# Projection and edge work in one block, scalars' residual on ScalarE and TensorE, one late node tile beside the last group

## The diff under test

The first block and the second become one, without the join between them: each engine waits, behind its branch, on semaphores for the constants, the copies and the table's writes. Each of the 13 chunks has an output buffer of its own. In `finish`, GpSimd's two operations per batch go: ScalarE scales and shifts the scalars, and TensorE adds `x` to them while it turns them (two accumulating matmuls against the identity in place of one transpose). The first of the two late node tiles is begun in the step of the last group, with its polynomial between the last two additions into the node rows; a further entry of `complete` tests that the edges allow it. The rows that SyncE fetches go in 11 bundles instead of 10.

```diff
-BUNDLES = SLOTS * TURN - 2
+BUNDLES = SLOTS * TURN - 1
...
+    def begin(self, engine):
+        engine.wait_ge(self.patterns, 5)
+        engine.wait_ge(self.copied, self.tiles)
+        for s in range(2):
+            engine.wait_ge(self.up_out[s], 16 * ((self.chunks + 1 - s) // 2))
     def count(self, engine):
         if engine not in self.counts:
+            engine.wait_ge(self.misfit_made, 1)
             self.counts[engine] = engine.value_load(self.misfit[0:1, 0:1], min_val=0, max_val=P)
...
 def bundle(q):
-    return q * P // BUNDLES, (q + 1) * P // BUNDLES
+    return P // 4 * q // BUNDLES * 4, P // 4 * (q + 1) // BUNDLES * 4
...
+        block = top.enter_context(nc.Block())
         with ExitStack() as ctx:
...
-            up_sb = [sb(f"up_sb{s}", [P, CH, 2, J, C]) for s in range(2)]
+            up_sb = [sb(f"up_sb{k}", [P, len(tiles), 2, J, C]) for k, tiles in enumerate(chunks)]
...
-            block = ctx.enter_context(nc.Block())
...
-                for s in range(2):
-                    sp.wait_ge(up_out[s], 16 * ((len(chunks) + 1 - s) // 2))
...
                 def project(k):
                     s = k % 2
-                    at_least(act, up_out[s], 16 * (k // 2))
...
-        with nc.Block() as block:
-            path = Path(misfit)
+        path = Path(misfit, misfit_made, patterns, copied, up_out, sz)
...
-                if phase == 0 and not (isinstance(m, int) and m < 1):
-                    fetch_rows(m - 1, BUNDLES - 1)
+                if phase < 2 and not (isinstance(m, int) and m < 1):
+                    fetch_rows(m - 1, BUNDLES - 2 + phase)
...
             with path.fast(pool):
+                path.begin(pool)
                 run_steps(pool, step, sz, 0)
...
# TensorE, end of step(...)
+                if static and g == G - 1:
+                    pe.wait_ge(added, G - 2)
+                    node.linear(pe, sz.early, 1, late_ps[sz.early])
...
                 pe.wait_ge(added, G)
-                for k in range(sz.early, sz.tiles):
-                    pe.wait_ge(node.o_squared, k - 1)
-                    node.linear(pe, k, k % 2, late_ps[k % 2])
-                for k in range(sz.early, sz.tiles):
-                    node.back(pe, k, k % 2, late_ps[k % 2])
+                node.linear(pe, sz.early + 1, 0, late_ps[sz.early + 1])
+                node.back(pe, sz.early, 1, late_ps[sz.early])
+                node.back(pe, sz.early + 1, 0, late_ps[sz.early + 1])
...
# VectorE, step(...)
                 if not (static and g < 2):
                     add_nodes(g - 2)
+                if static and g == G:
+                    for part in range(9):
+                        node.contract(dve, sz.early, 1, acc, part)
...
# finish, TensorE
-                    for j in range(J):
+                    nc.tensor.matmul(z_ps[s][q][:, 0, :], z[s][:, q, 0, :], identity[:, :], start=True, stop=False)
+                    nc.tensor.matmul(z_ps[s][q][:, 0, :], x[:, t, 0, :], identity[:, :], start=False, stop=True)
+                    for j in range(1, J):
                         last = nc.tensor.transpose(z_ps[s][q][:, j, :], z[s][:, q, j, :],
                                                    identity[:, :])
...
# finish, ScalarE
+            def scale_scalars(m):
+                tiles, s = batches[m], m % 2
+                at_least(act, z_turned, tiles.start - Q)
+                nc.scalar.activation(z[s][:, 0:len(tiles), 0, :], o[:, 0, tiles.start:tiles.stop, 0, :], ACT.Identity,
+                                     bias=shift[:, 1:2], scale=gain[:, 2:3]).then_inc(scaled, 1)
...
                 nc.scalar.activation(sd[s][:, 0:used, :], mv[s][:, 0:used, :, 1], ACT.Sqrt,
                                      bias=eps_col[:, 0:1]).then_inc(sd_done, 1)
+                if m + 2 < len(batches):
+                    scale_scalars(m + 2)
...
-        @block.gpsimd
-        def _(pool):
-
-            pool.wait_ge(gain_step, 4)
-            for m, tiles in enumerate(batches):
-                s, of = m % 2, slice(tiles.start, tiles.stop)
-                to = z[s][:, 0:len(tiles), 0, :]
-                at_least(pool, z_turned, tiles.start - Q)
-                nc.gpsimd.tensor_scalar(to, o[:, 0, of, 0, :], gain[:, 2:3], shift[:, 1:2], ALU.mult,
-                                        ALU.add).then_inc(scaled, 1)
-                pool.wait_ge(scaled, m + 1)
-                nc.gpsimd.tensor_tensor(to, to, x[:, of, 0, :], ALU.add).then_inc(scalars_done, 1)
```

More of the change, by code:

```diff
@@ L20 @@
 BANKS = 4
+CH = 2
 STRIP = P // BANKS
@@ L49, in __init__ @@
         self.half = self.tiles * P
+        self.chunks = -(-self.tiles // CH)
         self.rows = 2 * self.half
@@ L74, with __init__ @@
 class Path:
-    def __init__(self, misfit):
-        self.misfit = misfit
+    def __init__(self, misfit, misfit_made, patterns, copied, up_out, sz):
+        self.misfit, self.misfit_made = misfit, misfit_made
+        self.patterns, self.copied, self.up_out = patterns, copied, up_out
+        self.tiles, self.chunks = sz.tiles, sz.chunks
         self.counts = {}
+    def begin(self, engine):
[3 more added lines that the diff above has]
+            engine.wait_ge(self.up_out[s], 16 * ((self.chunks + 1 - s) // 2))
     def count(self, engine):
         if engine not in self.counts:
+            engine.wait_ge(self.misfit_made, 1)
             self.counts[engine] = engine.value_load(self.misfit[0:1, 0:1], min_val=0, max_val=P)
@@ L218, in sb @@
                 return ctx.enter_context(nc.sbuf_tensor(name, shape, dt))
-            CH = 2
             chunks = [range(t, min(t + CH, sz.tiles)) for t in range(0, sz.tiles, CH)]
@@ L229, in build @@
             order = sb("order", [P, G])
-            complete = sb("complete", [P, sz.early])
+            complete = sb("complete", [P, sz.early + 1])
             first_i = sb("first_i", [P, BANKS, G], I32)
@@ L249, in build @@
             counted = sem("p1_counted")
-            block = ctx.enter_context(nc.Block())
+            misfit_made = sem("p1_misfit_made")
             @block.sync
@@ L292, in project @@
                     s = k % 2
-                    at_least(act, up_out[s], 16 * (k // 2))
                     for q, t in enumerate(chunks[k]):
                         act.wait_ge(up_done, t + 1)
-                        nc.scalar.activation(up_sb[s][:, q, :, :, :].rearrange("p h j c -> p j h c"),
+                        nc.scalar.activation(up_sb[k][:, q, :, :, :].rearrange("p h j c -> p j h c"),
                                              up_ps[s][q][:, :, :, :], ACT.Copy).then_inc(copied, 1)
@@ L300, in project @@
                         up_dram[2 * P * chunks[k].start:2 * P * chunks[k].stop, :].rearrange("(q p) f -> p q f", p=P),
-                        up_sb[s][:, 0:len(chunks[k]), :, :, :].rearrange("p q h j c -> p (q h) (j c)"),
+                        up_sb[k][:, :, :, :, :].rearrange("p q h j c -> p (q h) (j c)"),
                     ).then_inc(up_out[s], 16)
@@ L338, in _ @@
                 nc.vector.scalar_tensor_tensor(
-                    out=complete[:, :], in0=lane_row[:, 0:sz.early], scalar=float(-2 * P),
+                    out=complete[:, sz.early:], in0=lane_row[:, sz.early:sz.early + 1], scalar=float(-2 * P),
+                    in1=first_f[:, G - 2:G - 1], op0=ALU.mult, op1=ALU.add)
+                nc.vector.scalar_tensor_tensor(
+                    out=complete[:, 0:sz.early], in0=lane_row[:, 0:sz.early], scalar=float(-2 * P),
                     in1=first_f[:, SLOTS * sz.node_from - 1:SLOTS * (sz.node_from + sz.early) - 1:SLOTS],
@@ L380, in _ @@
                 dve.wait_ge(counted, 1)
-                nc.vector.tensor_copy(misfit[:, :], count_ps[0:1, :]).then_inc(dve_step, 1)
-                dve.wait_ge(dve_step, 13 + 2 * (BANKS - 1))
+                nc.vector.tensor_copy(misfit[:, :], count_ps[0:1, :]).then_inc(misfit_made, 1)
             @block.tensor
@@ L402, in _ @@
                 nc.tensor.matmul(count_ps[:, :], ones[:, :], far[:, 0:1], start=True, stop=True).then_inc(counted, 1)
-        with nc.Block() as block:
-            path = Path(misfit)
[L406 to L414, removed]
+        path = Path(misfit, misfit_made, patterns, copied, up_out, sz)
+        node = NodeWork(nc, top, sz, x, sums, parts)
+        any_pool = edges_any(nc, block, path, sz, up_dram, sums_dram, dst_pt, dst_rows, load_edges, idx, sh, rbf,
+                             loaded, parts, lane_col, base_i, sums)
+        collect(nc, block, path, sz, sums_dram, identity, sums, node)
+        edges_near(nc, block, path, sz, up_dram, hand_in, load_edges, idx, sh, rbf, loaded, parts, lane_row, rel, strip_at,
+                   base_i, sums, node)
+        block.gpsimd(any_pool)
+        finish(nc, block, sz, x, sums, out, identity, fold_halves, parts, eps_col, node)
 def edges_near(nc, block, path, sz, up_dram, hand_in, load_edges, idx, sh, rbf, loaded, parts, lane_row, rel, strip_at, base_i,
@@ L454, in edges_near @@
```

(31 more changed lines are left out.)

## The computation

```python
up0, up1 = h0 @ W_up0, einsum('ncx,cd->ndx', h1, W_up1)
r = silu(silu(silu(edge_rbf @ M1) @ M2) @ M3)
tpw = (r @ M4).reshape(-1, 4, C)
x0, x1 = up0[snd], up1[snd]
m0e = tpw[:, 0] * x0 * sh0 + tpw[:, 3] * einsum('ecx,ex->ec', x1, sh1) * inv3
m1e = tpw[:, 1] * x0 * sh1 + tpw[:, 2] * x1 * sh0
msg0, msg1 = segment_sum(m0e, rcv), segment_sum(m1e, rcv)
A0, A1 = msg0 @ W_lin0, msg1 . W_lin1
B0, B1 = polynomials of A0 and vv = sum(A1 * A1)
o0, o1 = B0 @ WB0 + h0 @ Wsc0, B1 . WB1 + h1 . Wsc1
n0 = (o0 - mean over nodes) * rsqrt(var + eps) * gamma0 + beta0
n1 = o1 * rsqrt(mean over nodes of |o1|^2 / 3 + eps) * gamma1
out = layernorm(x + concat(n0, n1))
```

## Baseline

| what | value |
|---|---|
| time, median of 3 (lowest to highest) | 2086.77 us (2086.31 to 2087.63) |
| the profiled execution: time, span | 2086.36 us, 2084.6 us |
| PE busy | 1853.4 us (89%) |
| DVE busy | 1491.4 us (72%) |
| POOL busy | 1493.2 us (72%) |
| ACT busy | 524.9 us (25%) |
| DMA in the first of 40 slices (52.1 us each) | 304 GB/s |
| mean granted TensorE clock, share of full speed | 0.952 |

### One profiled run, no edit

The page is one execution under the profiler, slowest core; times in us unless marked ns, Lnnn a source line. Parts: engine busy times, 40 slices in busy tenths (PEclk is TensorE's granted clock), DMA queues, the critical chain, the costliest instruction groups (busy, mean ns, idle before and its releaser), DMA issues.

```text
span 2084.6 us, 57401 instructions
## 1 busy us (share of the span) xinstructions
PE 1853.4 (89%) x18510; PEld 1025.0 (49%) x18510; DVE 1491.4 (72%) x3613; ACT 524.9 (25%) x1006; POOL 1493.2 (72%) x1582
## 2 busy tenths in 40 slices
PE   5798889898988989898889999999999999999964
PEld 5354444444444444444445555555555555545543
DVE  4577666766766667666767877778787877787758
ACT  2222222222222222222222222222222222222225
POOL 2777777777777777777777777777777777777712
PEclk8799999999999999999999999999999999999985
DMA  8344444444444444444444444444444444444403
GB/s 304 110 117 116 117 116 118 116 116 118 117 116 116 119 117 116 119 116 116 117 117 115 117 119 116 117 117 116 117 119 117 116 119 116 116 118 117 114 18 127
DMA packets 132036, 248.25 MB, mean 119 GB/s; under 512 B 58864, under 2 KB 73856, under 8 KB 131680
## 3 DMA queue, kind: packets, MB, share of 16 engines
q0 software_dynamic: 74256, 202.87, 34.1%
q1 hardware_dynamic: 50816, 34.46, 5.8%
q10 hardware_dynamic: 6608, 6.55, 0.9%
HBM read 230.64 MB, written 13.11 MB: 117 GB/s over the span
## 4 chain that ended last, share of the span: by engine, by line
POOL 44%; issue 19%; PE 16%; DVE 8%; DMA 4%; SPq 4%; DVEq 1%; ACT 1%; POOLq 0%; ACTq 0%
POOL near_X L526 43%; DVE near_prod L725 4%; PE near_tpw_ps L565 4%; DMA near_X<-up_rows,edges 4%; PE near_hid_ps L552 2%; PE near_sum_ps L589 2%; SPq L511 2%; PE near_sum_ps L586 2%; SPq L507 2%; PE near_hid_ps L547 2%; PE near_hid_ps L542 1%; PE near_tile_ps L1282 1%; PE near_sum_ps L600 1%; DVE near_prod L721 1%; DMA rbf<-rbf_in_dram 1%
## 5 line engine op out<-in xcount | busy, mean ns | idle before, releaser
L526 POOL DMA_INDIRECT near_X<-up_rows,edges x1547 | 1462.8, 946 | 511.7 <-issue 497.1
L725 DVE TENSOR_TENSOR near_prod<-near_tpw_ps,near_X 128x384 f32<-128x384 f32 x1564 | 789.2, 545 | 0.0
L721 DVE TENSOR_TENSOR near_prod<-near_tpw_ps,near_X 128x256 f32<-128x256 f32 x782 | 325.2, 416 | 453.0 <-DMA near_X<-up_rows,edges 307.4
L653 ACT ACTIVATE near_hid<-near_hid_ps 128x512 f32<-128x512 f32 x588 | 351.1, 597 | 1062.9 <-PE near_hid_ps L552 483.9
L565 PE MATMUL near_tpw_ps<-table,near_hid 64*128 64x256 f32 x3136 | 463.9, 412 | 2.1 <-DVE near_prod L725 2.1
L565 PEld LDWEIGHTS near_tpw_ps<-table,near_hid 64*128 64x128 f32 x3136 | 280.6, 191 | 198.1 <-issue 115.9
L586 PE MATMUL near_sum_ps<-near_prod,near_hot 128*24 128x256 f32 x3130 | 251.8, 393 | 119.2 <-DVE sums L735 119.1
L589 PE MATMUL near_sum_ps<-near_prod,near_hot 128*24 128x128 f32 x9378 | 336.9, 276 | 0.0
L589 PEld LDWEIGHTS near_sum_ps<-near_prod,near_hot 128*24 128x24 f32 x9378 | 276.4, 104 | 71.4 <-issue 4.2
L542 PE MATMUL near_hid_ps<-rbf,table 32*128 32x512 f32 x392 | 225.6, 656 | 45.9 <-issue 45.1
L552 PE MATMUL near_hid_ps<-near_hid,table 128*128 128x512 f32 x392 | 229.8, 669 | 1.4 <-ACT near_hid L653 1.4
(11 more groups left out here) (134 smaller groups left out, 688.7 us busy)
## 6 DMA issues: line engine op xcount, KB each, us to landing
near_X<-up_rows SPq DMA_DIRECT2D x2048, 1.0 KB
near_X<-up_rows,edges POOLq DMA_INDIRECT x1547
rbf<-rbf_in_dram SPq DMA_DIRECT2D x196, 64.0 KB
x<-x_cm_dram SPq DMA_DIRECT2D x12, 512.0 KB, 13.6
up_rows<-up_sb ACTq DMA_DIRECT2D x12, 512.0 KB, 3.0
out_dram<-fin_y SPq DMA_DIRECT2D x12, 512.0 KB, 2.9
edges<-edges_in_dram SPq DMA_DIRECT2D x196, 20.0 KB
table<-table_dram SPq DMA_DIRECT2D x1, 998.0 KB, 9.2
```

Source lines behind the costliest of these rows:

```text
L526: pool.indirect_dma_start(out=X[u][:, t, :], out_offset=None, in_=up_dram[:, :], in_offset=bass.IndirectOffsetOnAxis(ap=idx[u][:, t:t + 1] ...
L653: nc.scalar.activation(out[:, :], hid_ps[:, :], ACT.Silu).then_inc((act1, act2, act3)[layer], 1)
L721: nc.vector.tensor_tensor(prod[u % 2][:, t, 0::7, :], tpw_ps[b][:, 0:n, 0::3, :], X[u][:, from_t, 0:C].unsqueeze(2).to_broadcast([P, n, 2, ...
L725: done = nc.vector.tensor_tensor(prod[u % 2][:, t, 1 + 3 * v:4 + 3 * v, :], tpw_ps[b][:, 0:n, 1 + v:2 + v, :].to_broadcast([P, n, 3, C]), ...
```

## On the chip

Faster: a run takes 0.70% less time than it did.

The changed kernel takes 2071.59 us (median of 4, 2069.38 to 2072.93) against 2086.54 us before (2085.76 to 2087.63): 15.0 us less, ratio 0.9930, 95% interval 0.9918 to 0.9942. The profiled execution took 2069.38 us, its span is 2067.6 us.

A forecast was written before the change was run, and what follows sets the result against it. The prediction took GpSimd's gathers to set the time from first to last; start, late tile and finish sum to -6 - 1.5 - 5 = -12.5 us from 2086.8 us, giving 2074.3 us, range 2070 to 2079.5 us.

The forecast's parts named there:

- the gathers run without a hole: First to last gather: 1547 GpSimd gathers of about 1.25 us each, some 1934 us; TensorE's and VectorE's lag costs nothing.
- the start gains 6 us: Before the first gather: table writes, not held by two buffers, land near 46.5 us; first gather near 47.3 us, -6 us.
- the late tile moved ahead of the last addition gains 1.5 us: After the last gather: one 4.3 us polynomial moves earlier, its linear (about 2 us) delays the last sums; -1.5 us kept.
- `finish` gains 5 us: In `finish`: VectorE's residual operations without GpSimd lose about 0.6 us a batch, over some eight batches -5 us.
- TensorE's work per batch grows from 1.94 us (at 1.2 GHz) to about 3.2 us and still fits: In `finish`: TensorE grows from 1.94 to an estimated 3.2 us a batch, inside a batch of about 3.5 us.
- the gathers' step could grow by 1%: Gather loop: SyncE's new bundles or new code lengthen the step, +19 us, giving 2093 us; chance of slower 0.03.

## Review

### Why the prediction was right, and which terms were off

The main cause: the kernel is bound by GpSimd's 1547 gathers from the first to the last, 1932.65 to 1932.98 us in each of seven profiled kernels, so it gained what the change took off ahead of the first gather and behind the last one. Of the 15.0 us, 7.5 us come from the earlier first gather (45.68 us instead of 53.18 us), which is mainly the work of the 13 output buffers; 5 to 6 us come from `finish`, where VectorE's residual no longer runs beside GpSimd; the rest lies between the last gather and `finish`, where the size of what the moved late tile gave isn't settled.

- **Step: the gathers run without a hole, so only their start and what follows them count.** Right. With the projection's two buffers put back in the changed kernel, the first gather started 7.5 us later (53.22 against 45.68 us), the gathers took the same 1932.65 us, and the time was 7.5 us longer (2079.11 against 2071.59 us).
- **Step: the start gains 6 us, since the writes of the table no longer wait for buffers.** Right in its mechanism, too small. ScalarE had waited for a buffer before each pair of copies, and the DMA engines ran at 214 GB/s from 30 to 40 us; with 13 buffers they ran at 381 GB/s. The prediction put 340 GB/s and a last landing near 46.5 us; it came at 44.65 us. With the 13 buffers alone in the old kernel the first gather moved from 53.18 to 46.95 us and the time fell by 7.2 us, so the buffers did most of it; leaving out the join between the blocks is worth the last 1.3 us (46.95 against 45.68 us). That 1.3 us shows with 13 buffers only: with two, the first gather came at 53.22 us without the join and at 53.18 us with it.
- **Step: the late tile moved ahead of the last addition gains 1.5 us: one polynomial (4.3 us) less at the end, but its linear delays the last sums.** Both parts were there. The delay was 2.5 us: from the last gather to the last addition 21.2 us, against 18.7 us with the tile put behind the last group again, at like granted clocks (0.73 and 0.71 from 8 to 12 us after the last gather). From there to ScalarE's table load, where the last products ran at 2.4 GHz in both, it took 10.6 us, against 14.9 us in the kernel before with 13 buffers: 4.3 us less, the one polynomial. Together that is 1.8 us, and by medians putting the tile back cost 1.6 us, but within overlapping intervals. So the size isn't settled: TensorE's clock moves this tail by more. The changed kernel and the one with GpSimd's part put back have the same instructions up to the table load, and took 31.8 and 34.7 us from the last gather to there; the kernel before and the same with 13 buffers took 35.95 and 32.56 us.
- **Step: `finish` gains 5 us, because VectorE's residual runs faster without GpSimd beside it.** Right: 57.4 us instead of 62.5 us. VectorE's larger residual operation (128x512) takes 0.74 us in each full batch, where it took 1.21 us beside GpSimd. With GpSimd made to do the same operations for nobody, the five full batches in which its addition began ahead of that operation took 4.07 to 4.24 us, and the five in which it came later 3.46 to 3.47 us, two of these with TensorE at 1.2 GHz throughout and one at 2.4 GHz. Neither a wait on GpSimd nor the clock explains it. The Trainium skill, "SBUF — State Buffer", section Who interferes with whom, says that a VectorE instruction with two SBUF inputs contends with a GpSimd instruction that reads SBUF, since its second input comes through an interface the two share; the trace agrees (0.74 against 1.21 us).
- **Step: TensorE's work per batch grows from 1.94 us (at 1.2 GHz) to about 3.2 us and still fits.** It fits. The estimate is near the lower clock's figure: in a batch at 1.2 GHz (granted clock 0.50, in the kernel with GpSimd busy for nobody) TensorE was busy for 2.92 us. At 2.4 GHz (granted clock 1.00 from 2028 to 2036 us in the changed kernel) a batch's products took 1.86 us, from 2028.26 to 2030.12 us. The batch stayed at 3.46 us at either level.
- **Risk named: the gathers' step could grow by 1%.** It didn't: 945 ns each with the same gaps, with 11 bundles in the new block.

The differences of the medians add up: 7.5 us for the two buffers put back, 6.0 us for GpSimd's part put back (2077.64 against 2071.59 us), 1.6 us for the late tile put back, in all 15.1 us against 15.0 us measured. That they meet so closely is luck: the 95% intervals of these four kernels reach 2.3 to 3.4 us to either side. The predicted 12.5 us was short by 1.5 us at the start and by about 1 us behind the last gather.

### What to carry to other kernels

Where one engine runs without a gap through the middle, look for what ends ahead of its first instruction and what follows its last; here a start that came 7.5 us later cost 7.5 us of the time, and the engines' busy shares don't show it. Here a store loop with two buffers left the DMA engines partly idle between a landing and the next write (214 GB/s, with 13 buffers 381 GB/s); if the memory is free until the next stage, try giving each chunk its own buffer. Work handed to GpSimd for relief wasn't free for VectorE here (0.74 us became 1.21 us): compare one VectorE operation with and without GpSimd beside it in the same trace.

### What the runs showed of the hardware that was not expected

- The same instructions between the last gather and the square root table took 31.8 us in one profiled execution and 34.7 us in another. Timeline rows of the last tile's linear, in the changed kernel and in the one with GpSimd's part put back:

```profile
1999.97 2.05 PE L1309 MATMUL near_tpw_ps<-sums,table 128*128 128x128 f32 x16 [1.37 <-DVE sums L754]
```

```profile
2001.40 3.68 PE L1309 MATMUL near_tpw_ps<-sums,table 128*128 128x128 f32 x16 [1.37 <-DVE sums L754]
```

  TensorE had been idle for 1.37 us before both; in the second execution it had also run at 0.50 from 1986.55 to 1990.55 us, while the first had 0.73 over its like stretch. Why one execution falls to 1.2 GHz here and the other does not stays open; the changed kernel's times (2069.38 to 2072.93 us) spread over 3.6 us, somewhat more than this difference.
- The interference goes both ways. In the kernel where GpSimd made its two operations for nobody, its scaling of 128x256 took 0.56 us alone (at 2025.27 us) and 1.23 us where it began at 2027.20 us and VectorE's larger residual operation began 0.14 us later and kept its 0.75 us.
- Leaving out the join did not bring TensorE to work at once: its first edge matmul came at 51.06 us, 5.4 us after the first gather (before: 61.35 us, 8.2 us after it). No run here isolated what it does in that time; the gathers hid it.
